# Graph-attention scores from f16 halves of h: DMA turns and f16 dot products in place of f32 transposes on TensorE, low halves on VectorE

**Profiler page.** One profiled execution on the slowest core, in us unless ns is written; L12 is line 12 of the kernel. 1 busy time (PEld: TensorE's weight loads), 2 busy tenths in 40 slices (PEclk: granted clock), 3 DMA queues, 4 the chain that ended last, 5 costly groups with the idle time before them and its releaser, 6 DMA issues.

```text
span 611.8 us, 9451 instructions
## 1 busy us (share of the span) xinstructions
PE 578.0 (94%) x3797; PEld 379.8 (62%) x3797; DVE 435.9 (71%) x717; ACT 332.7 (54%) x420; POOL 42.9 (7%) x40
## 2 busy tenths in 40 slices
PE   4998949999989999999999999999999999999994
PEld 2766848889645555555555555687557855587552
DVE  7999699997679999993499779362474335542555
ACT  4568466569999989891898234044132333142112
POOL 1056100000000000000000030042000020000000
PEclk9999779999998999999999999999999999999998
DMA  9960078662600000000000001240200000000112
GB/s 306 356 239 2 3 180 186 142 90 50 237 1 0 2 2 0 1 1 0 1 2 1 1 1 43 91 193 0 70 1 0 1 1 2 1 0 1 41 43 84
DMA packets 40459, 36.36 MB, mean 59 GB/s; under 512 B 28414, under 2 KB 30078, under 8 KB 40288
## 3 DMA queue, kind: packets, MB, share of 16 engines
q1 hardware_dynamic: 40416, 35.76, 19.5%
HBM read 23.36 MB, written 5.84 MB: 48 GB/s over the span
## 4 chain that ended last, share of the span: by engine, by line
PE 80%; DVE 13%; ACT 2%; issue 2%; DMA 1%; DVEq 1%; ACTq 0%
PE bank L1689 36%; PE bank L1774 21%; PE bank L1731 13%; PE bank L1647 2%; DVE MSK L1140 2%; DVE EX L1153 2%; PE bank L1569 2%; DVE HL L1169 2%; DVE EX L1157 1%; PE bank L1652 1%; DVE OR L1013 1%; DVE BHL L1239 1%; PE bank L1558 1%; PE bank L1524 1%; DMA AT<-HL 1%
## 5 line engine op out<-in xcount | busy, mean ns | idle before, releaser
L1689 PE MATMUL bank<-BHL,WKh 128*128 128x418 f16 x1152 | 206.4, 341 | 2.1 <-DVE BHL L1239 2.1
L1689 PEld LDWEIGHTS bank<-BHL,WKh 128*128 128x128 f16 x1152 | 111.7, 97 | 96.2 <-DVE BHL L1239 2.5
L1774 PE MATMUL bank<-C,YH 128*128 128x418 f16 x360 | 122.4, 340 | 0.0
L1774 PE MATMUL bank<-C,YL 128*128 128x418 f16 x360 | 122.3, 340 | 0.0
L1470 DVE SCALAR_TENSOR_TENSOR Z<-bank,yback,dvb 128x418 f32<-128x418 f32 x36 | 23.4, 651 | 52.1 <-PE bank L1774 52.1
L950 ACT ACTIVATE bnc<-bnm,tiny 128x1 f32<-128x1 f32 x12 | 3.5, 296 | 91.7 <-DVE bnm L1478 91.7
L1774 PEld LDWEIGHTS bank<-C,YH 128*128 128x128 f16 x360 | 35.3, 98 | 28.8 <-issue 0.8
L1647 PE MATMUL bank<-AT,hH 128*128 128x256 f16 (+1 forms) x200 | 45.8, 277 | 7.7 <-DMA AT<-HL 7.7
L1774 PEld LDWEIGHTS bank<-C,YL 128*128 128x128 f16 x360 | 35.2, 98 | 28.0
L912 ACT ACTIVATE YH<-bank,dvl 128x512 f16<-128x512 f32 x30 | 20.4, 686 | 56.6 <-PE bank L1731 56.6
L1416 DVE SCALAR_TENSOR_TENSOR YL<-bank,dvl,YH 128x512 f16<-128x512 f32 x30 | 22.0, 749 | 39.1 <-ACT YH L912 39.1
(11 more groups left out here) (220 smaller groups left out, 963.7 us busy)
## 6 DMA issues: line engine op xcount, KB each, us to landing
WKf<-in_wk SPq DMA_DIRECT2D x9, 1024.0 KB, 6.6
c_scratch<-C SPq DMA_DIRECT2D x10, 320.0 KB, 3.0
C<-c_scratch SPq DMA_DIRECT2D x1, 3200.0 KB, 10.3
GWf<-in_gwT SPq DMA_DIRECT2D x3, 1024.0 KB, 11.5
XT<-in_xT SPq DMA_DIRECT2D x1, 2500.0 KB, 9.3
outT<-Z SPq DMA_DIRECT2D x3, 625.0 KB, 3.0
hx<-in_x SPq DMA_DIRECT2D x1, 1280.0 KB, 6.9
Wt<-in_WT SPq DMA_DIRECT2D x1, 1024.0 KB, 9.1
```

The lines of the kernel that those rows point to most:

```text
L1689: ins = mm(bank[:, 4 * (g % 2) + o, 0:G], lhs, rhs, start=(u == 0 and q == 0 and i == 0), stop=(u == UNITS - 1 and q == PAIR - 1 and i == 2))
L1774: ins = mm(bank[:, u % YB, 0:G], Y[:, j, o * P:(o + 1) * P], C16[:, j, g * G:(g + 1) * G], start=(j == 0 and i == 0), stop=(j == NT - 1 an ...
```

**Timings so far.**

| what | value |
|---|---|
| median of 3 runs | 618.08 us (612.05 to 620.51) |
| the profiled execution, its time / its span | 613.95 us / 611.8 us |
| TensorE / VectorE / ScalarE / GpSimd busy, share of the span | 94% / 71% / 54% / 7% |
| granted TensorE clock, mean | 0.982 |
| VectorE's last operation of the counting loop ends | 62.6 us |
| first mask with a maximum (L1140) starts | 66.98 us |
| VectorE busy, 100 to 128 us | 26.69 of 28.00 us |
| TensorE busy, 100 to 128 us | 27.75 of 28.00 us |

**Task.**

```python
h = relu(layernorm(x))                       # 1250 x 512
s = (h @ W) @ a[:512, 0]                     # one number per node
t = (h @ W) @ a[512:, 0]
e = leaky_relu(s[row] + t[col], 0.2)
att = segment_softmax(e, row)                # over the edges of a row
agg = segment_sum(att[:, None] * h[col], row)
x = x + silu(agg) @ base_w.T + splines(agg, spline_w)
# then layernorm, relu and three layers of graph convolution on 512 features
```

**Change tried.** The dot products of h with W·a no longer go through f32 transposes on TensorE. ScalarE makes h and its high half in one step of the loop, VectorE instead of GpSimd makes the low half one group later, and DMA turns both halves two tiles at a time into `hT` (f16). W·a is scaled to a fixed length and split into f16 halves (`bounds`). TensorE then makes the rows of three sets of tiles (`rows`) and their columns (`cols`) from products of f16 halves. The last five loads of spline weights stand behind the turns in the queue of the DMA, and the stores of `C16` come one tile later. The bound that shifted the exponents becomes a constant with the scale set in the exponential.

```diff
--- before.py
+++ after.py
@@ -70,17 +70,20 @@
 S_STATS = {0: 4, 6: 9}
 VECTORS_AT = {1: (0, 1), 2: (2, 3)}
 VECTORS_OUT, BOUND_AT = 3, 4
-BOUND = 1.02
+UNIT = 64.0
+SHIFT = 1480.0
 ORDER, ORDER_SUM, ORDER_FLAG = 3, 5, 6
 ROOTS_A, ROOTS_B = 2, 8
-SCALES_A, SCALES_B = 4, 10
-TURN_AT = (5, 6, 8, 9, 11, 12, 14, 15, 16, 17)
-COLS = 4
-ROW_AT, ST_AT, WA_AT, NORM_AT = 256, 384, 448, 460
-ROUND_AT = 2
+SCALES_A, SCALES_B = 4, 9
+H_AT = (5, 6, 7, 8, 9, 11, 12, 13, 14, 15)
+ROWS_IN = (12, 17, 19)
+COLS_IN = (13, 18, 19)
+H_SETS = ((0, 4), (4, 8), (8, 10))
+ST_AT, WA_AT, NORM_AT = 384, 448, 460
 GROUP_TILES = ((0, 2), (2, 4), (4, 6), (6, 8), (8, 10))
 OUT_AFTER = {3: 0, 5: 1, 7: 2}
-ROWS_AT = (11, 17)
+ROWS_AT = (14, 19)
+WK_FIRST = 4
 OWN_MASKS = 2
 SCALE_STEP, SQUARES_STEP = 6, 4
 WEIGHTS_AT = {7: 0, 8: 1}
...
@@ -128,20 +131,21 @@
         OMW = at("OMW", Z1, [2, VIS, WIDE], F16)
         C16 = at("C16", Z1 + 6400, [NT, NP], F16)
         Wt = at("Wt", Z1, [DC, D], F32)
-        hT = at("hT", Z1 + 2048, [2, DC, P], F32)
-        wcol = at("wcol", Z1 + 3072, [DC, COLS], F32)
-        wjunk = at("wjunk", Z1 + 3104, [DC], F32)
-        wsum = at("wsum", Z1 + 3112, [1], F32)
-        bnx = at("bnx", Z1 + 3120, [NT, 6], F32)
-        mvx = at("mvx", Z1 + 3184, [NT, 2], F32)
-        d16 = at("d16", Z1 + 3328, [KS, P], F16)
-        s16 = at("s16", Z1 + 3648, [KS, P], F16)
-        JST = at("JST", Z1 + 4096, [2, D], F16)
+        hT = at("hT", Z1, [2, NT, DC, P], F16)
+        bnx = at("bnx", Z1 + 6144, [NT, 6], F32)
+        mvx = at("mvx", Z1 + 6208, [NT, 2], F32)
+        wraw = at("wraw", Z1 + 6232, [DC, 2], F32)
+        wjunk = at("wjunk", Z1 + 6240, [DC, 2], F32)
+        wsum = at("wsum", Z1 + 6248, [1], F32)
+        wunit = at("wunit", Z1 + 6256, [DC, 2], F32)
+        wsplit = at("wsplit", Z1 + 6264, [3, DC, 2], F16)
+        d16 = at("d16", Z4 + 10752, [KS, P], F16)
...
@@ -507,12 +512,23 @@
             sp.dma_start(hx[:, FIRST_TILES:NT - 1, :], x[FIRST_TILES * P:(NT - 1) * P, :].rearrange("(t p) d -> p t d", p=P)
                          ).then_inc(x_in, 16)
             sp.dma_start(hx[0:TAIL, NT - 1, :], x[(NT - 1) * P:N, :]).then_inc(x_in, 16)
-            for i in range(KB):
+            def spline_weights(i):
                 if i >= 2:
                     sp.wait_ge(wk_in(i - 2), wk_count(i - 2))
                 sp.dma_start(WKf[:, i, :].rearrange("p (c o) -> p c o", c=DC),
                              wk[i * D:(i + 1) * D, :].rearrange("(c p) o -> p c o", p=P)).then_inc(wk_in(i), 16)
+
+            for i in range(WK_FIRST):
+                spline_weights(i)
             sp.dma_start(gpar[:, :, :, :], gvec).then_inc(gpar_in, 16)
+            sp.wait_ge(wa_done, 1)
+            for b, (t0, t1) in enumerate(H_SETS):
+                for t in range(t0, t1, 2):
+                    for k, (half, set_) in enumerate(((hH, h_high), (hL, h_low))):
+                        sp.wait_ge(set_, t + 2)
+                        sp.dma_start(hT[:, k, t:t + 2, :, :].rearrange("p t c n -> p (t c) n"),
+                                     half[:, t:t + 2, :].rearrange("p t d -> p (t d)"), transpose=True).then_inc(hT_in[b], 16)
+                    spline_weights(WK_FIRST + t // 2)
 
             for s in range(NT):
                 q, _ = place(s)
@@ -522,7 +538,7 @@
                 sp.dma_start(turned(s, 0), HL[:, s % 2, 0, :], transpose=True).then_inc(hi_in[q], 16)
                 sp.wait_ge(att_low, s + 1)
                 sp.dma_start(turned(s, 1), HL[:, s % 2, 1, :], transpose=True).then_inc(lo_in[q], 16)
-                for t in range(2 * s, min(2 * s + 2, NT)):
+                for t in range(2 * s - 2, 2 * s) if 1 <= s <= NT // 2 else ():
                     sp.dma_start(c16_dram[:, t, :], C16[:, t, :]).then_inc(c16_out, 16)
 
             sp.wait_ge(agg_unit, DC * len(GROUP_TILES))
@@ -567,10 +583,6 @@
                                     pattern=[[-1, P]], channel_multiplier=1)
             pool.drain()
             nc.gpsimd.tensor_copy(ident16[:, :], ident[:, :]).then_inc(consts_set, 1)
-            for t in range(NT):
-                pool.wait_ge(h_high, t + 1)
-                nc.gpsimd.tensor_tensor(hL[:, t, :], hx[:, t, :], hH[:, t, :], ALU.subtract).then_inc(h_low, 1)
-
             pool.wait_ge(agg_unit, DC * len(GROUP_TILES))
             nc.gpsimd.memset(XT[:, :, N:NGP], 0.0).then_inc(xpad_set, 1)
             nc.gpsimd.memset(LNS[:, NGP:NP], 0.0).then_inc(xpad_set, 1)
...
@@ -646,44 +658,34 @@
                 nc.scalar.activation(hx[:, t, :], hx[:, t, :], ACT.Relu, bias=lnr[:, 1, t:t + 1],
                                      scale=lnr[:, 0, t:t + 1]).then_inc(h_rows, 1)
 
-            def turned(t):
-                act.wait_ge(h_turned, t + 1)
-                if t >= 2:
-                    act.wait_ge(strow_done, t - 1)
-                nc.scalar.copy(hT[:, t % 2, :, :], bank[:, 3, :]).then_inc(h_cols, 1)
-
-            def dots(t):
-                act.wait_ge(strow_done, t + 1)
-                if t >= 2:
-                    act.wait_ge(st_done, t - 1)
-                nc.scalar.copy(strow[0:COLS, t % 2, :], bank[0:COLS, 2, ROW_AT:ROW_AT + P]).then_inc(strow_set, 1)
+            def rounded(t):
+                act.wait_ge(h_rows, t + 1)
+                nc.scalar.copy(hH[:, t, :], hx[:, t, :]).then_inc(h_high, 1)
 
             def columns_out():
-                act.wait_ge(st_done, NT)
-                nc.scalar.copy(st[:, :, :].rearrange("p t k -> p (t k)"), bank[:, 2, ST_AT:ST_AT + NT * COLS]
+                act.wait_ge(cols_in, len(H_SETS))
+                nc.scalar.copy(st[:, :, :].rearrange("p t k -> p (t k)"), bank[:, 2, ST_AT:ST_AT + NT * 2]
                                ).then_inc(st_set, 1)
 
             def vectors():
                 act.wait_ge(wa_done, 1)
                 both = bank[:, 2, WA_AT:WA_AT + 2 * DC].rearrange("p (c k) -> p c k", k=2)
-                nc.scalar.copy(wcol[:, :, 0:2], both)
-                nc.scalar.mul(wcol[:, :, 2:3], both[:, :, 0:1], BEND)
-                nc.scalar.mul(wcol[:, :, 3:4], both[:, :, 0:1], -BEND).then_inc(wa_set, 1)
-                act.wait_ge(wa_set, 1)
-                nc.scalar.activation(wjunk[:, :], wcol[:, :, 1:2].rearrange("p c k -> p (c k)"), ACT.Square,
-                                     accum_out=wsum[:, 0:1]).then_inc(wa_squared, 1)
+                nc.scalar.copy(wraw[:, :, :], both).then_inc(wa_set, 1)
+                nc.scalar.activation(wjunk[:, :, :].rearrange("p c k -> p (c k)"), bank[:, 2, WA_AT:WA_AT + 2 * DC],
+                                     ACT.Square, accum_out=wsum[:, 0:1]).then_inc(wa_squared, 1)
 
             def vector_bound():
                 act.wait_ge(wa_norm, 1)
                 nc.scalar.activation(bnd[:, 0:1], bank[:, 2, NORM_AT:NORM_AT + 1], ACT.Sqrt, bias=tiny[:, 0:1],
-                                     scale=BOUND * D).then_inc(bound_in, 1)
+                                     scale=1.0 / (UNIT * UNIT)).then_inc(bound_in, 1)
 
             def rows_low(b):
                 c0, c1 = b * 512, min((b + 1) * 512, NP)
-                act.wait_ge(st_done, c1 // P)
+                act.wait_ge(rows_in, b + 1)
+                if b == 2:
+                    act.wait_ge(cols_in, len(H_SETS))
                 act.wait_ge(rises_set, 1)
-                act.wait_ge(bound_in, 1)
-                nc.scalar.activation(SHIFTED[:, c0:c1], trow[:, c0:c1], ACT.Identity, bias=bnd[:, 0:1])
+                nc.scalar.activation(SHIFTED[:, c0:c1], trow[:, c0:c1], ACT.Identity, bias=cen[:, 7:8])
                 nc.scalar.mul(LOW[:, c0:c1], trow[:, c0:c1], LEAK).then_inc(rows_copied, 1)
 
             rows_fanned(0)
@@ -703,24 +705,19 @@
                     roots(1, *V_DONE[7], NT)
                     nc.scalar.activation(mv[:, 0, 0:1], tiny[:, 0:1], ACT.Exp)
                 for t in range(NT):
-                    if n == TURN_AT[t]:
-                        turned(t)
-                for t in range(NT):
-                    if n == TURN_AT[t] + 1:
-                        dots(t)
-                for t in range(NT):
-                    if n == TURN_AT[t] - 1:
+                    if n == H_AT[t]:
                         activations(t)
+                        rounded(t)
                 for b in range(2):
                     if n == ROWS_AT[b]:
                         rows_low(b)
+            rows_low(2)
             columns_out()
-            rows_low(2)
 
             def exponential(s):
                 act.wait_ge(bent, s + 1)
                 act.wait_ge(exp_bias, s + 1)
-                nc.scalar.activation(ex(s), ex(s), ACT.Exp, bias=bex[:, s:s + 1]).then_inc(exps, 1)
+                nc.scalar.activation(ex(s), ex(s), ACT.Exp, bias=bex[:, s:s + 1], scale=bnd[:, 0:1]).then_inc(exps, 1)
 
             def weight_high(s):
                 act.wait_ge(inv_set, s + 1)
...
@@ -1061,13 +1058,24 @@
                 dve.drain()
```

(136 more changed lines are left out.)

**After the run.** The kernel now needs 0.59% more time.

The changed kernel takes 618.25 us (median of 20 runs, 617.25 to 620.1); beside it the kernel before has a median of 613.93 us over 20 runs (611.27 to 621.21). The ratio is 1.0059 (95% interval 1.0038 to 1.0080): slower by about 3.6 us by this ratio, while the two medians lie 4.3 us apart.

A forecast was written before the change was run, and what follows sets the result against it. VectorE was taken to pace the counting loop: about 5 us less work, mostly given back through ScalarE waits of 2 to 3 us and a serial end of the loop, left about -1.5 us: 616.5 us, range 609 to 625 us.

The forecast's parts named there:

- VectorE sets the pace of the loop: In the counting loop, VectorE was taken to set the pace, waiting only 0.22 us between 31 us and 62.5 us.
- sharing with GpSimd stretches its second comparison: In nine groups of the counting loop, 1.44 us beside GpSimd's subtraction instead of 0.48 us; about 8.6 us come back.
- The subtraction: In the counting loop, VectorE gains ten subtractions of low halves, estimated at 0.65 us from a row of 1026 ns.
- the small operations: In the counting loop, VectorE gains some 1.3 us of operations for the unit vectors, nine at 0.15 us, an estimate.
- VectorE's net: In the counting loop, VectorE's work after regained time, lost casts, added subtractions and small operations: about 5 us less.
- The waits for ScalarE's halves: In the counting loop, VectorE's subtraction waits on ScalarE's copy, activation and cast: some 2 to 3 us in all.
- TensorE was only credited with what it lost: In the counting loop, TensorE loses its f32 transposes and f32 dot products; no size was given.
- The turned halves: At the loop's end, the last pair is ready near 55 us, and TensorE gets it turned near 62 us.
- The masks: After the counting loop, the masks start near 65.5 us where they started at 66.98 us.
- The shift reaches the end nearly whole: From the masks on, VectorE paces attention to 128 us and TensorE the rest, keeping about -1.5 us to the end.

**Why the prediction was wrong.**

The prediction was 1.5 us less time; the kernel became 3.6 us slower by the ratio to the kernel before. The main cause is VectorE's new waits for ScalarE's high halves (ScalarE now makes h and its high half, and VectorE subtracts the low half from them): 7.3 us in the counting loop, where 2 to 3 us were foreseen. With ScalarE's activation and cast of a tile put ahead of the copy of the counts, and nothing else changed, they fell to 1.9 us, the first mask of the attention, which ends the counting stage, started 3.83 us earlier, of the 3.99 us that it had lost, and the time fell from 618.25 to 614.25 us (ratio to the kernel before 1.0015 instead of 1.0059). The mask was foreseen at 65.5 us and started at 70.97 us. Of these 5.5 us, 3.8 are the waits; the other 1.6 us were still there without them, behind TensorE's new blocks of work and a wait of 1.2 us for turned halves ahead of one of them.

That 618.25 us lies within the stated range of 609 to 625 us, and near the 616.5 us foreseen, is luck: the sum started from 618.08 us, the median of three runs of the kernel before, and over 20 runs that median is 613.93 us.

- **VectorE sets the pace of the loop, and sharing with GpSimd stretches its second comparison: right, with TensorE close behind.** Beside GpSimd's subtraction that comparison took 1.44 us, elsewhere 0.48 us; after the change none from 31 us on took more than 0.486 us. With the subtraction alone moved to VectorE in the kernel before, they were short too; VectorE's last comparison then ended 2.1 us earlier and the mask started 1.37 us earlier. The trace of the kernel before shows a turn-taking rather than a slowdown. In these lines GpSimd's subtraction starts 0.17 us after the start of VectorE's first comparison and ends 1.01 us after its end; the second comparison starts at 32.80 us and ends at 34.24 us, 0.35 us after the subtraction:

```profile
31.66 1.22 DVE L1013 TENSOR_TENSOR OR<-iota,rwin 128x2048 f16<-128x2048 f16 x1
31.83 2.06 POOL L572 TENSOR_TENSOR hL<-hx,hH 128x512 f16<-128x512 f32 x1 [28.25 <-DVE hH L1066]
```

  The subtraction takes 2.07 us beside VectorE's comparisons and 1.15 us alone, and the second comparison is longer by 0.96 us. The Trainium skill (SBUF — State Buffer, Who interferes with whom) says that a VectorE instruction with two inputs from SBUF contends with a GpSimd instruction that reads SBUF, and that the ports they share are an exclusive lock. The trace agrees, with 0.92 us of blocking on GpSimd's side and 0.96 us on VectorE's.
- **The subtraction was put at 0.65 us, the small operations at 1.3 us, VectorE's net at about 5 us less: right.** The subtraction took 0.69 us, the small operations 1.05 us, and VectorE's busy time from 9 us to the first mask fell from 52.97 to 48.06 us.
- **The waits for ScalarE's halves were put at 2 to 3 us in all: this step failed.** They were 7.3 us, in five waits. The chain of one group could be added up beforehand (comparison's end, count, copy, activation, cast: some 2.9 us). VectorE is back after 1.53 us, or after 2.13 us where another subtraction lies between, which gives waits of 1.36 and 0.76 us. But ScalarE does more in some groups: the statistics of a tile in group 6 (a wait of 0.78 us), the roots and a table load of 1.28 us in group 8 (2.23 us), and behind TensorE's first set of rows the count itself came late (2.14 us). Each wait also delays VectorE's next comparisons, and with them the next counts, for which ScalarE's copies in turn wait (21.7 us in all).
- **TensorE was only credited with what it lost: this was missing from the sum.** Its f32 work had been spread, some 2.2 us in a group with all of it; the new sets of rows are blocks of 4.74 and 3.97 us in front of counts. With 4 instead of 12 products in a set, and the waits left, the first mask started 2.3 us earlier, and the time was 616.16 us (ratio 1.0040). With the waits removed and the sets left whole, VectorE's last comparison ended at 59.8 us, but TensorE was busy with the second set, the last counts and the last set until 65.9 us, and the mask started at 67.14 us. Both edits together gave 5.08 us, not the sum of 6.1, since the turned halves then came last.
- **The turned halves were seen as the last to arrive at TensorE, near 62 us: wrong for this kernel.** The last two turns were issued at 59.91 and 61.20 us and landed by 66.1 us, and even that cost nothing: TensorE, behind its counts and blocks, took them up at 68.22 us, and it started each set of rows right behind a count. With VectorE faster the turns do come last: with both edits TensorE waited 4.6 us ahead of its sets. With all loads of spline weights ahead of the turns as well it waited 4.6 us again, ahead of the first set, and the mask started at 65.81 us instead of 65.89 us.
- **The masks were put near 65.5 us: 70.97 us measured.** VectorE's last comparison ended 3.0 us later than before, the last count came 0.2 us later behind it, and from its end to the mask it took 2.6 us where it took 1.8 us; ScalarE's copies of two sets of rows now stand behind the copy of the last count.
- **The shift reaches the end nearly whole: right.** From the first mask to the end it is 545.1 us, against 544.8 us before.

**What to carry to other kernels.**

An engine that is busy all the time may be busy with blocked instructions. Before its work is moved, look how long the same instruction takes where the neighbour rests. When work is moved off one engine, follow the whole round that the new consumer waits on, through every engine, in each iteration and with all that stands in its queue: here 4.9 us less work on VectorE was paid for with 7.3 us of waiting. Work that depends on nothing in the round, like the activation and the cast here, is worth trying ahead of the instruction that waits for the round; here that brought the next stage 3.83 us forward. Then look for what comes next: with the waits gone TensorE's blocks set the end of the stage, with shorter blocks the turned halves did, and even the changed kernel with both edits, which leaves two of three products out of its rows, can't be told from the kernel before (613.19 us, ratio 0.9990, 0.9965 to 1.0015).

**What was not expected of the hardware.**

In the kernel after, twelve matmuls of 512 columns took 4.74 us in a stretch whose granted clock is 1.00 (2.4 GHz), 395 ns each. By the spline network's matmuls of 418 columns, 227 in 40.43 us or 178 ns each, an estimate is 218 ns. TensorE had been mostly idle before: 1.43 us busy in the 7 us from 35 to 42 us. The second set ran in 3.97 us after the granted clock had fallen to 0.50 (1.2 GHz), behind 3 us from 54 to 57 us without any matmul, and while it rose again. Sixteen counts took 0.72 us ahead of the first set and 0.56 us behind it, both at a granted clock of 1.00. In the two kernels with the activation first and sets of four products, four matmuls of 512 columns took 1.86 to 1.88 us, both where the granted clock was 0.50 from 28 to 67 us and where it was 1.00. Why these sets were so slow at the full granted clock stays open. At 218 ns each, twelve matmuls would take 2.6 us, an estimate; what such sets would bring at the first mask was not measured.
